# Moving the attended product's reciprocal square root from VectorE to GpSimd

### Which function is being tuned?

```python
def _ln(x, g):
    mu = jnp.mean(x, -1, keepdims=True)
    var = jnp.mean((x - mu) ** 2, -1, keepdims=True)
    return (x - mu) * jax.lax.rsqrt(var + 1e-05) * g
...
attn = jax.nn.softmax(sim, axis=-1)              # sim from _ln(text), keys of 77 contexts and a null
out = jnp.einsum('bhij,bhjd->bhid', attn, v)
attended = _ln(out @ Wo, out_gamma)              # 4096 rows of 256
activated = jnp.tanh(attended) + text
moe_out = _moe(activated, probs, w_gate, w1, w2) # 8 experts, 2 per token, capacity 256
x = x + jnp.tanh(moe_out + activated)
...                                              # then a second layer: routed and shared experts
```

### What does the change do?

One power operation on GpSimd.

VectorE adds epsilon to the variance right after it has it, ahead of the subtraction of the mean, and signals `var_ready`. GpSimd, at the start of its step and ahead of its probabilities, raises the two columns to the power -0.5, and signals `rstd_ready`. The 12 VectorE operations (shift, seed, nine of Newton, copy) of every step with a norm go. ScalarE's tanh now also waits for `z_ready`, since `rstd_ready` no longer comes from VectorE.

```diff
@@ ScalarE, att_step
                 if C:
+                    act.wait_ge(z_ready, s - 2)
                     act.wait_ge(rstd_ready, s - 2)
                     for u in range(2):
                         last = A_(z[1 - par][:, u, :], z[1 - par][:, u, :], ACT.Tanh, scale=rstd[:, u:u + 1])
@@ VectorE, att_step
                     for u in range(2):
                         last = ve.bn_aggr(mv_out[:, u, :], st6[:, u, :])
                     link(last)
+                    if known(s, 4):
+                        v.wait_ge(rstd_ready, s - 3)
+                    ve.tensor_scalar(var[:], mv_out[:, :, 1], EPS, None, ALU.add).then_inc(var_ready, 1)
                     if known(s, 5):
                         v.wait_ge(a_ready, s - 4)
...
                     last.then_inc(text_ready, 1)
-                if C:
-                    link(ve.tensor_scalar(var[:], mv_out[:, :, 1], EPS, None, ALU.add))
-                    if known(s, 4):
-                        v.wait_ge(tanh_ready, s - 3)
-                    rsqrt(rstd[:], var[:], nwt[:])
-                    ve.tensor_copy(nwt[:], rstd[:]).then_inc(rstd_ready, 1)
                 if A:
                     mask_and_max(1)
...
-            run_steps(v, att_step, -1, 6, 12, 12, chain, 2 * 14)
+            run_steps(v, att_step, -1, 6, 12, 12, chain, 2 * 2)
@@ GpSimd, start
+            const(po.memset(nhalf[:], -0.5))
@@ GpSimd, att_step
+                if C:
+                    pool.wait_ge(var_ready, s - 2)
+                    if known(s, 4):
+                        pool.wait_ge(tanh_ready, s - 3)
+                    po.tensor_tensor(rstd[:], var[:], nhalf[:], ALU.pow).then_inc(rstd_ready, 1)
                 for u in range(2):
                     if M:
                         pool.wait_ge(rec_ready, 2 * s - 1 + u)
```

More of the change, by code:

```diff
@@ L163, in build @@
             rstd = sa("rstd", [P, 2])
-            nwt = sa("nwt", [P, 2])
+            nhalf = sa("nhalf", [P, 2])
             first_slot = sa("first_slot", [P, B, E])
@@ L202, in build @@
             "kv_ps", "k_ev", "v_ev", "m_ps", "m_ev", "vw_ps", "vw_ev", "maskb_ready"))
+        var_ready = sem("var_ready")
         (text_ready, textT_ps, textT_ready, att_ps, z_ready, rstd_ready, tanh_ready, a_ready,
@@ L248, in build @@
         FILL = 5
-        NCONST = 12
+        NCONST = 13
         M2 = G1 + GS
@@ L1529, in scatter_rows @@
                                               AR[:, j, :], None).then_inc(done, 16)
+            pool.wait_ge(consts, NCONST)
             run_steps(pool, att_step, 0, 6, 14, 15)
```

### What does the profiler show before the change?

How to read it: one execution, slowest core, us unless ns; L and a number is a source line. 1 busy time by engine, 2 the same in 40 slices (tenths; PEclk the granted TensorE clock), 3 DMA queues, 4 the chain that set the end, 5 groups by cost and what they waited for, 6 DMA issues and landing times.

```text
span 1420.5 us, 29657 instructions
## 1 busy us (share of the span) xinstructions
PE 1318.0 (93%) x10056; PEld 1270.1 (89%) x10056; DVE 960.1 (68%) x1975; ACT 824.4 (58%) x1826; POOL 550.2 (39%) x470
## 2 busy tenths in 40 slices
PE   3889997739999999999988999899999999999997
PEld 2768886629999999999988999899999999999997
DVE  2668887748555557776867653347777777777774
ACT  1177774424444444444543656468888888888884
POOL 2023332653764334355435037703333333333334
PEclk9899998959999999999996999999999999999999
DMA  6153133774665556656655234537777777777774
GB/s 196 67 175 123 68 120 116 253 274 144 185 180 149 132 161 193 167 144 179 175 154 178 90 108 173 203 135 239 232 232 231 231 226 234 230 230 230 230 230 99
DMA packets 140396, 252.60 MB, mean 178 GB/s; under 512 B 19008, under 2 KB 118576, under 8 KB 126000
## 3 DMA queue, kind: packets, MB, share of 16 engines
q1 hardware_dynamic: 88528, 181.85, 36.9%
q0 software_dynamic: 32608, 49.70, 16.9%
q10 hardware_dynamic: 19200, 20.30, 4.1%
HBM read 165.70 MB, written 73.52 MB: 168 GB/s over the span
## 4 chain that ended last, share of the span: by engine, by line
PE 75%; DVE 7%; POOL 7%; issue 4%; ACT 3%; DMA 2%; SPq 0%; DVEq 0%; ACTq 0%; POOLq 0%
PE bank L626 62%; POOL xs L1528 6%; PE bank L571 3%; PE bank L618 3%; PE bank L554 2%; ACT area L789 2%; PE bank L668 1%; PE bank L519 1%; DVE area L1148 1%; PE bank L495 1%; PE bank L539 1%; PE bank L562 1%; DMA sb<-in_sb 1%; DVE text L982 1%; SPq L314 0%
## 5 line engine op out<-in xcount | busy, mean ns | idle before, releaser
L626 PE MATMUL bank<-x_h,w_h 128*128 128x256 f32 x1392 | 403.7, 290 | 0.6 <-DVE h_l L1325 0.6
L626 PE MATMUL bank<-x_l,w_h 128*128 128x256 f32 x1392 | 396.1, 285 | 0.0
L626 PE MATMUL bank<-x_h,w_l 128*128 128x256 f32 x1392 | 396.0, 284 | 0.0
L626 PE MATMUL bank<-w_h,h_h 128*128 128x256 f32 x1392 | 394.9, 284 | 0.0
L626 PE MATMUL bank<-w_h,h_l 128*128 128x256 f32 x1392 | 394.4, 283 | 0.0
L626 PE MATMUL bank<-w_l,h_h 128*128 128x256 f32 x1392 | 394.2, 283 | 0.0
L1235 DVE TENSOR_TENSOR w_l<-raw,w_h 128x1024 fp32r<-128x1024 f32 x224 | 264.6, 1237 | 13.9 <-ACT w_h L832 13.9
L626 PEld LDWEIGHTS bank<-x_h,w_h 128*128 128x128 f32 x1392 | 269.4, 194 | 0.8 <-issue 0.8
L626 PEld LDWEIGHTS bank<-x_l,w_h 128*128 128x128 f32 x1392 | 269.4, 194 | 0.0
L626 PEld LDWEIGHTS bank<-x_h,w_l 128*128 128x128 f32 x1392 | 269.0, 193 | 0.0
L626 PEld LDWEIGHTS bank<-w_l,h_h 128*128 128x128 f32 x1392 | 267.4, 192 | 0.0
(11 more groups left out here) (218 smaller groups left out, 1763.6 us busy)
## 6 DMA issues: line engine op xcount, KB each, us to landing
raw<-in_W1b SPq DMA_DIRECT2D x39, 1024.0 KB
raw<-in_W2b SPq DMA_DIRECT2D x39, 1024.0 KB, 5.3
text<-xs SPq DMA_DIRECT2D x71, 256.0 KB, 5.0
xs<-fill ACTq DMA_DIRECT2D x26, 680.0 KB, 5.0
raw<-in_W1a SPq DMA_DIRECT2D x16, 1024.0 KB
raw<-in_W2a SPq DMA_DIRECT2D x16, 1024.0 KB, 5.0
b2b<-in_b SPq DMA_DIRECT2D x39, 128.0 KB, 4.6
X<-in_x SPq DMA_DIRECT2D x4, 1024.0 KB, 11.9
```

The source lines that it names most:

```text
L626: last = mm(dst, lhs(c, p), rhs(c, q), start=(c == 0 and n == 0), stop=(c == chunks - 1 and n == 2))
```

### How long did it take before?

| what | value |
|---|---|
| profiled execution, time | 1422.02 us |
| its span in the profile | 1420.5 us |
| TensorE busy | 1318.0 us (93%) |
| VectorE busy | 960.1 us (68%) |
| ScalarE busy | 824.4 us (58%) |
| GpSimd busy | 550.2 us (39%) |
| attention steps with a norm (first to last tanh) | 104.6 to 287.6 us |
| the last indirect DMA of the first half begins | 307.29 us |
| share of the chain that ended last: PE, DVE, POOL, ACT | 75%, 7%, 7%, 3% |

### Faster or slower?

New time over old: 1.002, so close to no change.

The changed kernel takes 1424.85 us (median of 20 runs, 1422.39 to 1426.90), the kernel before, timed beside it, 1422.12 us (20 runs, 1419.12 to 1423.44). The ratio is 1.002, with a 95% interval of 1.0013 to 1.0027: slower by 2.7 us. The profiled execution of the changed kernel took 1425.46 us.

What follows compares the result with a forecast made beforehand. TensorE was taken to bound the steady steps, GpSimd's order of DMAs and additions those from 16; -0.4 - 0.8 + 0.6 - 0.7 + 3.2 = +1.9 us gave 1424.0 us, between 1420.8 and 1427.0 us.

Steps and rivals of the forecast that it cites:

- the step from the attention to the end: After the attention: the summed +1.9 us should reach the end unchanged, since TensorE bounds what follows.
- steady steps 3 to 12, said to be bound by TensorE: Steady attention steps: VectorE gives up about 2.4 us a step, but only TensorE's idle time can go; 0.4 us gained.
- Newton gone before routing: Step 12, where VectorE goes straight into routing: 0.8 us gained of the 2.45 us from epsilon to the next masking.
- epsilon ahead of the mean's subtraction: Steps 13 to 15: epsilon operation now precedes the subtraction TensorE waits for; about 0.2 us each, 0.6 us lost.
- step 16, the wait for the Newton result: Step 16 on GpSimd: most of the addition's 1.13 us wait goes, less a 0.4 us power operation; 0.7 us gained.
- steps 17 and 18, power and wait for tanh: GpSimd, steps 17 and 18: power behind the DMAs, then tanh and hand-overs; 1.6 us a step, 3.2 us lost.

### Why was the prediction right?

The forecast was 1424.0 us, little changed. The changed kernel takes 1424.85 us and the kernel before 1422.12 us: a loss of 2.7 us where a sum of +1.9 us was forecast. The largest term of that sum had the right cause. Smaller terms were mis-sized in opposite directions, one of them agrees with the first pair of traces by luck, and the step from the attention to the end did not hold, so the closeness of the total is in part luck.

The main cause of the loss is GpSimd's order in steps 17 and 18 of the attention, which are 3.86 us longer together. There GpSimd sends routed rows with indirect DMAs, and the expert products wait for the last of these. The kernel before had the Newton result and the tanh ready while GpSimd was sending; now the power operation stands behind six DMAs, and the addition waits for the tanh behind it. With the power kept through step 16 and Newton given back to VectorE in steps 17 and 18 alone, the kernel took 1419.59 us, 2.3 us faster than the kernel before. With the power in those two steps alone it took 1426.76 us, 4.9 us slower. With the two power operations moved up in GpSimd's order, so that tanh was done in time, it took 1422.71 us.

The attention runs as overlapping steps; steps 3 to 18 have a norm, a tanh and a residual addition on GpSimd, and a stretch below goes from the start of one such addition to that of another. Each of the two kernels was traced twice. As a gain (-) or loss (+) of the changed kernel in us:

| stretch, with the terms of the sum | predicted | first pair of traces | second pair |
|---|---|---|---|
| ahead of the addition of step 3 (ahead of the change's effect) | none | -0.46 | -0.14 |
| steady steps 3 to 12, said to be bound by TensorE | -0.4 | -1.28 | -1.31 |
| steps 12 to 15: Newton gone before routing (-0.8), epsilon ahead of the mean's subtraction (+0.6) | -0.2 | -1.19 | +0.53 |
| step 16, the wait for the Newton result | -0.7 | -0.36 | -0.37 |
| steps 17 and 18, power and wait for tanh | +3.2 | +3.86 | +3.88 |
| step 18 to the first expert tile | none | 0.00 | +0.15 |
| sum up to the expert products | +1.9 | +0.57 | +2.74 |

Three stretches repeat in both pairs: the steady steps, step 16, and steps 17 and 18. They come to +2.2 us, near the forecast of +1.9 us, because the steady steps gained 0.9 us more than was said and steps 17 and 18 lost 0.7 us more.

- The loss in steps 17 and 18 was put at 1.6 us a step: power 0.4, tanh 0.9, hand-overs 0.3. The steps grew by 1.92 and 1.94 us. The size that was off is the power operation: 0.72 us for two columns, a fact that no row of before held. The wait behind it is 1.17 us, as forecast.
- The steady steps were said to gain no more than TensorE's idle time, 0.2 us a pair, since TensorE was busy 23.03 of 23.22 us. That bound was too tight: the pairs went to 22.77 us, 0.45 us less. In the kernel before, the chain that ended last ran through VectorE's Newton operations, its masking and ScalarE's exponentials into TensorE, and the first product of the step behind them counted 2.42 us; in the changed kernel the chain of these steps is TensorE alone, and that product counts 2.16 us. From the chain before, and then after:

```profile
161.24 0.17 DVE rstd L963
...
167.20 2.42 PE bank L571 x10
```

```profile
165.17 2.16 PE bank L572 x10
```

  So TensorE's busy time held waiting. Where ends of matmuls are modelled, busy time is no floor.
- In step 12 a gain of 0.8 us was forecast, and from its addition to the next the first pair shows 0.84 us. That agreement is for the most part luck, for the granted clock of TensorE differs. The stretch from the addition of step 12 to that of step 13, with length, busy times, granted clock (1.00 is full), DMA share and GB/s: in the kernel before; with the power in this step and Newton in 17 and 18; in the changed kernel; and in the kernel before with two idle power operations (nobody waits for an idle operation) added on GpSimd behind this stretch:

```profile
209.45:228.29 18.84, 13.81 (x63) 11.04 (x63) 15.41 (x54) 8.77 (x41) 3.79 (x4) 0.82 0.34 117
```

```profile
206.01:225.04 19.03, 14.37 (x64) 11.58 (x63) 13.01 (x40) 8.76 (x41) 4.63 (x4) 0.82 0.34 115
```

```profile
206.77:224.77 18.00, 13.32 (x64) 10.77 (x63) 13.03 (x40) 8.76 (x41) 4.63 (x5) 0.91 0.35 122
```

```profile
204.71:222.92 18.21, 13.18 (x64) 10.65 (x63) 15.42 (x54) 8.76 (x41) 3.78 (x3) 0.91 0.36 121
```

  At 0.82 the kernel with the power is no faster than the one with Newton, and at 0.91 it is 0.2 us faster (0.4 us in the second trace of the changed kernel). With the same code, the stretch differs by 0.6 and 1.0 us between the two clocks. The same holds from step 12 to step 15: at a granted clock of 0.87, 53.01 to 53.68 us with Newton there and 53.54 and 53.77 us with the power; at 0.90, 52.36 us with Newton and 52.26 and 52.57 us with the power. So in these steps no effect of the change can be seen beside the clock's. Whether the change makes the higher clock more likely, the traces are too few to say.
- The epsilon operation ahead of the subtraction was priced as a whole operation, 0.2 us. It overlaps its neighbours: from the start of the last batch-norm operation to the subtraction 0.36 us pass in step 14, before it was 0.27 us, so 0.09 us a step.
- In step 16 the idle time of 1.13 us before the addition went, as predicted; the power operation took 0.72 us of it, not 0.4.
- The last step, that the sum would reach the end unchanged, failed. From the first expert tile to the end the two kernels should take the same time; the traces show 1107.8 and 1108.0 us before, and 1111.5 and 1109.9 us after. The long runs of expert tiles are equal, 83.63 us for seven tiles and 370.35 us for 31, in both kernels. The difference lies where TensorE waits and comes back: over six tiles between the layers 107.66 and 107.55 us before, 110.08 and 108.61 us after; over eight tiles around the second sending of rows 106.30 and 106.14, then 107.33 and 107.10 us.

After TensorE has waited for the hand-over between the layers, the granted clock is at the lower of its two levels (1.2 and 2.4 GHz) for a while, and not equally long. The first such stretch, in the first trace of the kernel before and then in that of the changed one:

```profile
745.25:758.90 13.65, 12.41 (x59) 12.38 (x60) 13.62 (x19) 3.66 (x9) 11.25 (x13) 0.50 0.62 205
```

```profile
744.60:761.66 17.06, 15.40 (x72) 14.97 (x73) 16.72 (x31) 4.55 (x11) 11.98 (x13) 0.50 0.62 209
```

The short length, 13.7 us, stands in four traces with a later stretch of 1107.8 to 1108.9 us: both of the kernel before, the one with Newton given back in steps 17 and 18, and the kernel before with two idle additions of 0.20 us. The long one, 17.1 us, stands in the first trace of the changed kernel and in five others, of 1110.2 to 1111.7 us: the power in steps 17 and 18 alone, that power moved up, two idle power operations ahead of the additions of 17 and 18 or ahead of step 15, and two idle additions of 0.66 us. The second trace of the changed kernel has the short one and 1109.9 us. The difference of the two lengths costs at most 1.7 us, an estimate from a clock at half, so this is a part of the 3.7 us and not all of it. The second trace of the changed kernel loses elsewhere: the clock comes back to the higher level 7.3 us after the first expert tile begins, in place of 5.9 us in the first trace of the kernel before, and that tile takes 10.92 us in place of 10.30; its second sending of rows takes 1.3 us longer.

What makes these pieces longer in the changed kernel is not settled. Two idle power operations in the kernel before added 4.2 us, of which the trace finds 1.5 us in GpSimd's additions; two idle additions of 0.66 us added 2.2 us; idle additions of 0.20 us added nothing; two idle power operations in a place where GpSimd waits anyway added 1.9 us. So neither the instructions nor the power nor the delay explains it alone. In the first pair of traces the stretch behind the attention holds all of the loss, since the gains ahead of step 17 nearly paid for steps 17 and 18; in the second pair the attention was 2.7 us longer and the later stretch 1.9 us.

### What carries over to other kernels?

An operation moved to another engine takes that engine's place in line: ask what stands before it in program order there, and who waits behind it, not only how many operations are saved. Here the same move gains where GpSimd has slack (1.3 us over the steady steps, 0.4 us in step 16) and loses in the two steps in which GpSimd itself sets the end, so it is worth making in the first only (1419.59 us). Price a small operation on the new engine from a run of it, and do not take a busy share near one as proof that nothing can be won. Before a gain of a microsecond in one stretch is put down to an edit, compare the granted clock of that stretch in both traces: here the same code took 0.6 and 1.0 us longer behind step 12 at 0.82 than at 0.91.

### What did the runs show of the hardware that was not expected?

- On GpSimd a power over 128x2 takes 0.72 us, about as long as an addition over 128x280 (0.66 us); an addition over 128x2 takes 0.20 us. The cost of the power is its own and not that of any small instruction.
- In the kernel before, VectorE's epsilon operation on two columns, 0.15 us in step 12, took 2.17 us in step 15. The timeline of all engines:

```profile
255.21 2.42 POOL L1511 TENSOR_TENSOR area<-area,srec 128x624 f32<-128x624 f32 x2
...
255.50 2.17 DVE L1191 TENSOR_SCALAR var<-mv_out 128x2 f32<-128x2 f32 x1
```

It ends at 257.67 us, just after GpSimd's two multiplications (257.63 us). The Trainium skill, "SBUF — State Buffer", section "SBUF: two separate sides", says that VectorE and GpSimd share a pair of ports as an exclusive lock, between a GpSimd operation and a VectorE operation that runs in a two-port mode or reads two operands from SBUF, and that the engine that comes second waits for the whole instruction. These rows agree with such a wait; no run here shows in which mode the epsilon operation runs. In step 16 of the kernel before the same operation took 2.83 us, ending at 269.05 us where GpSimd's two multiplications ended at 269.02 us; it began 0.37 us ahead of them, while GpSimd ran an indirect DMA. There it lay on the chain that ended last. In the changed kernel the epsilon operation of steps 15 and 16 comes ahead of those multiplications; in step 16 it takes 0.17 us.

```profile
266.22 2.83 DVE L1191 TENSOR_SCALAR var<-mv_out 128x2 f32<-128x2 f32 x1
```

- GpSimd's 64 indirect DMAs of the second sending took 83.26 or 83.27 us in both traces of the kernel before, and 84.54 us in the second trace of the changed one, where its timeline has single longer ones:

```profile
867.30 0.97 POOL L1533 DMA_INDIRECT xs<-AR,slot  x1 [0.30 <-issue]
868.58 1.50 POOL L1533 DMA_INDIRECT xs<-AR,slot  x1 [0.30 <-issue]
```

The first trace of the changed kernel had 83.26 us, so this comes and goes with the same program, and is one of the ways in which the later stretch differs. Of the other traces, 84.5 us stand in those with the power in steps 17 and 18 alone, with that power moved up, and with idle power operations in its place; in the other four it is 83.3 us.
